# Graph attention kernel: masks built on VectorE, one copy of both output banks, node words read once a group, and mark loads issued from ScalarE's queue

## The edit

- `put` is made by VectorE, one comparison for four tiles, just before the messages of the same bank; its inputs are a negated `iota_n` and `neg_rel`. ScalarE's four distances and one ReLU a bank are gone, and `put_ready` with them.
- ScalarE copies both planes of `out_ps` (128 x 2 x 511) in one instruction; VectorE's copy of 24 rows of plane 1 and the semaphore `den_kept` are gone.
- TensorE, VectorE and ScalarE read the words of a group into registers at its bank 0 (16, 4 and 4 words), not at each bank.
- The four transfers of `mark` and that of `whole_row` are issued by ScalarE, for a group three ahead, between `second_part(n)` and `keep_out(c, 3)`. SyncE no longer issues them.

```diff
@@ -958,10 +958,10 @@
         attr_filled, attr_drained = (by_slot(n, 2) for n in ("attr_filled", "attr_drained"))
         pick_ready, q_filled, q_drained = (by_slot(n, B) for n in ("pick_ready", "q_filled", "q_drained"))
         ke_done, prod_ready, logit_done = (by_slot(n, B) for n in ("ke_done", "prod_ready", "logit_done"))
-        put_ready, msg_ready, out_done = (by_slot(n, B) for n in ("put_ready", "msg_ready", "out_done"))
-        out_kept, den_kept = (by_slot(n, B) for n in ("out_kept", "den_kept"))
-        put_dist, joined, turn_done, exp_ready, weight_ready = (sem(n) for n in (
-            "put_dist", "joined", "turn_done", "exp_ready", "weight_ready"))
+        put_msg_ready, out_done = (by_slot(n, B) for n in ("put_msg_ready", "out_done"))
+        out_kept = by_slot("out_kept", B)
+        joined, turn_done, exp_ready, weight_ready = (sem(n) for n in (
+            "joined", "turn_done", "exp_ready", "weight_ready"))
         swept_done, ends_ready, carry_ready, inflow_ready = (sem(n) for n in (
             "swept_done", "ends_ready", "carry_ready", "inflow_ready"))
         third_part, rest_ready, third_ready = (sem(n) for n in ("third_part", "rest_ready", "third_ready"))
@@ -1014,7 +1014,8 @@
                 dve.wait_ge(const_ready, 4)
                 nc.vector.tensor_copy(row_tile[:].rearrange("p (k s) -> p k s", s=S),
                                       row_band[:].rearrange("p (s k) -> p k s", k=B)).then_inc(c_b, 1)
-                dve.wait_ge(c_b, 10)
+                nc.vector.tensor_scalar(iota_n[:], iota_n[:], -1.0, None, ALU.mult).then_inc(c_b, 1)
+                dve.wait_ge(c_b, 11)
 
             @block.tensor
             def _(pe):
@@ -1079,23 +1080,11 @@
                 def load_words(n):
                     i = n.slot
                     wait_alone(sp, out_kept[B - 1], n.plus(-3).count(), passed)
-                    wait_alone(sp, den_kept[B - 1], n.plus(-3).count(), passed)
                     tiles = bass.ds(n.g * A, A)
                     sp.dma_start(neg_rel[:, i, :], neg_cols[:, tiles]).then_inc(words_in[i], 16)
                     sp.dma_start(window[:, i, :, :], spans[:, tiles].rearrange("(a w) t -> a w t", a=1)).then_inc(words_in[i], 16)
                     sp.dma_start(begun[:, i, :], joint[tiles].rearrange("(a t) -> a t", a=1).to_broadcast([P, A])
                                  ).then_inc(words_in[i], 16)
-
-                def load_marks(n):
-                    b = n.slot
-                    wait_alone(sp, peak_done, n.plus(-3).count(**BELOW), passed)
-                    tiles = marks[bass.ds(n.g * A, A)].rearrange("(k s) m e -> s k (m e)", s=S)
-                    for s in range(S):
-                        sp.dma_start(mark[s * Q:(s + 1) * Q, b, :, :].rearrange("p m e -> p (m e)"),
-                                     tiles[s].rearrange("k (a x) -> k a x", a=1).to_broadcast([B, H, 4 * P])
-                                     ).then_inc(mark_in[b], 16)
-                    sp.dma_start(whole_row[:, b, :, :], whole[:, bass.ds(n.g * A, A)].rearrange(
-                        "(a w) j -> a w j", a=1).to_broadcast([H, 2, A])).then_inc(mark_in[b], 16)
 
                 def body(n):
                     load_attr(n, 0)
@@ -1104,7 +1093,6 @@
                     load_attr(n, 1)
                     load_q(n, 1)
                     load_words(n)
-                    load_marks(n)
                     if n.is_under(NG - 2):
                         load_cols(n.plus(2))
 
@@ -1131,7 +1119,7 @@
 
             @block.tensor
             def _(pe):
-                regs = [pe.alloc_register(f"shift{j}") for j in range(S - 1)]
+                regs = [pe.alloc_register(f"shift{t}") for t in range(A)]
 
                 def bank_free(kind, n, k):
                     (last_kind, at), then = two_back(kind, n, k)
@@ -1207,19 +1195,19 @@
                     nc.tensor.transpose(weight_ps, below[:], ident[:]).then_inc(turn_done, 1)
 
                 def out_bank(c, k):
-                    pe.wait_ge(words_in[c.slot], c.landed(48))
-                    pe.sem_inc(passed, 1)
-                    later = load_starts(pe, regs, window[0:1, c.slot, 1, k * S + 1:(k + 1) * S], SP - P)
+                    if k == 0:
+                        pe.wait_ge(words_in[c.slot], c.landed(48))
+                        pe.sem_inc(passed, 1)
+                        pe.load(regs, window[0:1, c.slot, 1, :])
+                    later = [pe.snap(regs[k * S + s], min_val=0, max_val=SP - P) for s in range(1, S)]
                     columns = [slice(0, P)] + [bass.ds(at, P) for at in later]
                     wait(pe, out_kept[k - 1], c.plus(-(k == 0)).count())
-                    wait(pe, den_kept[k - 1], c.plus(-(k == 0)).count())
                     if k == 0 and not c.is_from(1):
                         for i in range(2):
                             nc.tensor.matmul(out_ps[:, i, :].rearrange("p (s e) -> p s e", e=P), blank[:],
                                              blank[:].rearrange("p (a e) -> p a e", a=1).to_broadcast([P, S, P]),
                                              start=True, stop=True)
-                    pe.wait_ge(msg_ready[k], c.count())
-                    pe.wait_ge(put_ready[k], c.count())
+                    pe.wait_ge(put_msg_ready[k], c.count())
                     msg = messages_of(c, k)
                     for s in range(S):
                         nc.tensor.matmul(out_ps[:, 0, columns[s]], msg[:, s, :], put[:, k % 2, s, :],
@@ -1277,7 +1265,7 @@
 
             @block.vector
             def _(dve):
-                first_reg = [dve.alloc_register("first_node")]
+                firsts = [dve.alloc_register(f"first_node{k}") for k in range(B)]
 
                 def picks(n, k):
                     i = n.slot
@@ -1358,7 +1346,7 @@
                     nc.vector.tensor_tensor(
                         msg.rearrange("p s (h d) -> p s h d", d=DH), msg.rearrange("p s (h d) -> p s h d", d=DH),
                         heads.rearrange("p s (h a) -> p s h a", a=1).to_broadcast([P, S, H, DH]), ALU.mult
-                    ).then_inc(msg_ready[k], 1)
+                    ).then_inc(put_msg_ready[k], 1)
 
                 def rest_of(c):
                     dve.wait_ge(third_part, c.count(2, 1))
@@ -1372,16 +1360,24 @@
                     nc.vector.tensor_tensor(third[:, :, 2, :], rest[:].rearrange("p (t h) -> p t h", h=H),
                                             third[:, :, 1, :], ALU.subtract).then_inc(third_ready, 1)
 
-                def first_of(c, k):
+                def load_firsts(c):
 
                     wait_alone(dve, words_in[c.slot], c.landed(48), passed)
-                    first, = load_starts(dve, first_reg, window[0:1, c.slot, 0, k * S:k * S + 1], N)
-                    return first
+                    dve.load(firsts, window[0:1, c.slot, 0, 0:A:S])
+
+                def first_of(k):
+                    return dve.snap(firsts[k], min_val=0, max_val=N)
+
+                def put_masks(c, k):
+                    wait(dve, out_done[k - 2], c.plus(-(k < 2)).count())
+                    nc.vector.tensor_tensor(
+                        put[:, k % 2], iota_n[:].rearrange("p (a e) -> p a e", a=1).to_broadcast([P, S, P]),
+                        neg_rel[:, c.slot, k * S:(k + 1) * S].rearrange("p (s a) -> p s a", a=1).to_broadcast([P, S, P]),
+                        ALU.is_equal)
 
                 def carry_decay(c, first):
                     dve.wait_ge(weight_ready, c.count())
                     wait(dve, out_kept[B - 1], c.plus(-1).count())
-                    wait(dve, den_kept[B - 1], c.plus(-1).count())
                     column = acc[:, :, bass.ds(first, 1)]
                     nc.vector.tensor_tensor(column, column, decay[:].rearrange("p (a o) -> p a o", o=1), ALU.mult
                                             ).then_inc(decayed, 1)
@@ -1392,12 +1388,9 @@
                         dve.wait_ge(decayed, c.count())
                     else:
                         dve.wait_ge(out_kept[k - 1], c.count())
-                        dve.wait_ge(den_kept[k - 1], c.count())
                     column = acc[:, :, bass.ds(first, 1)]
                     nc.vector.scalar_tensor_tensor(out=column, in0=column, scalar=begun[:, c.slot, k * S:k * S + 1],
                                                    in1=out_ps[:, :, 0:1], op0=ALU.mult, op1=ALU.add).then_inc(joined, 1)
-                    nc.vector.tensor_copy(acc[0:3 * H, 1, bass.ds(first + 1, SP - 1)], out_ps[0:3 * H, 1, 1:SP]
-                                          ).then_inc(den_kept[k], 1)
 
                 def body(c):
                     n, m = c.plus(1), c.plus(2)
@@ -1405,8 +1398,9 @@
                     if mid:
                         place_ends(n)
                     if old:
+                        put_masks(c, 3)
                         messages(c, 3)
-                        keep_bank(c, 2, first_of(c, 2))
```

(55 more changed lines are left out.)

## What the kernel has to compute

```python
q_dst = q[dst]
k_src = k[src]
logits = ((q_dst * k_src).sum(-1) + (q_dst * e).sum(-1)) * SCALE
m = jax.ops.segment_max(logits, dst, num_segments=n)
ex = jnp.exp(logits - m[dst])
denom = jax.ops.segment_sum(ex, dst, num_segments=n)
attn = ex / denom[dst]
messages = attn[..., None] * v[src]
out = jax.ops.segment_sum(messages, dst, num_segments=n)
```

## The kernel as it stood

| | |
|---|---|
| time, median of 3 runs (lowest to highest) | 11191.43 us (11187.28 to 11191.45) |
| the profiled execution | 11185.77 us, span 11182.8 us |
| one group of the attention stage (8004.13 to 8026.74) | 22.61 us, 202 of them |
| busy from 8000 to 9000 us | PE 89%, DVE 59%, ACT 61%, POOL 73%; granted PE clock 0.88 |
| ACT, absolute distances for `put` (L1474) | 1021.1 us, 3228 of 390 ns |
| ACT, `put` from the distances (L1477) | 509.3 us, 808 of 630 ns |
| DVE, copy of the denominators (L1399) | 546.2 us, 808 of 676 ns |
| ACT, copy of the message sums (L1505) | 480.5 us, 808 of 595 ns |
| DVE, a 128x512 f32 product (L1294) | 554.6 us, 804 of 690 ns |
| ACT, two 128x512 copies in a row (L730, L478) | 1.08 us |

### One profiled run, no edit

How to read it: one execution, slowest core, us unless ns; L and a number is a source line. 1 busy time by engine, 2 the same in 40 slices (tenths; PEclk the granted TensorE clock), 3 DMA queues, 4 the chain that set the end, 5 groups by cost and what they waited for, 6 DMA issues and landing times. The chain is left out here.

```text
span 11182.8 us, 216744 instructions
## 1 busy us (share of the span) xinstructions
PE 6896.0 (62%) x45360; PEld 5748.8 (51%) x45360; DVE 4972.0 (44%) x19346; ACT 3797.9 (34%) x9042; POOL 8344.0 (75%) x6569
## 2 busy tenths in 40 slices
PE   1444444444444444444444678888888888888887
PEld 1433334433343433344333456666666666666666
DVE  2333333333333333333333656555565555655555
ACT  1111111111111111111111146666666666666664
POOL 1888888888888888888888377777777777777771
PEclk6666666666666666666666888888888888888886
DMA  9666666666666666666666667777777777777772
GB/s 213 105 106 105 106 106 106 106 106 105 107 106 105 106 105 106 107 106 106 106 105 107 210 192 205 201 203 204 202 204 202 202 204 201 205 202 202 204 203 72
DMA packets 2266464, 1665.00 MB, mean 149 GB/s; under 512 B 763524, under 2 KB 2024262, under 8 KB 2265830
## 3 DMA queue, kind: packets, MB, share of 16 engines
q0 software_dynamic: 628992, 668.10, 35.6%
q1 hardware_dynamic: 1631218, 963.68, 30.3%
q10 hardware_dynamic: 5877, 29.94, 0.7%
HBM read 1376.17 MB, written 284.55 MB: 149 GB/s over the span
## 5 line engine op out<-in xcount | busy, mean ns | idle before, releaser
L499 POOL DMA_INDIRECT rel_sum<-sums,row x3224 | 5003.7, 1552 | 1197.7 <-issue 633.9
L1125 POOL DMA_INDIRECT kv<-kv_rows,src_idx x3232 | 3261.9, 1009 | 1208.7 <-issue 961.4
L450 PE MATMUL coef_ps<-same,spread 128*128 128x128 f32 x6448 | 1632.0, 437 | 3539.4 <-DVE spread L418 2916.4
L450 PEld LDWEIGHTS coef_ps<-same,spread 128*128 128x128 f32 x6448 | 1422.0, 325 | 3715.6 <-DVE spread L418 3071.6
L432 DVE TENSOR_TENSOR row<-moved,src_col 128x8 int32<-128x8 f32 x403 | 70.3, 174 | 3782.5 <-DMA rel_sum<-sums,row 3782.4
L478 ACT ACTIVATE sums<-sum_ps 128x512 f32<-128x512 f32 x806 | 437.6, 595 | 2888.6 <-DMA rel_sum<-sums,row 2887.3
L472 ACT ACTIVATE coef<-coef_ps 128x512 f32<-128x512 f32 x806 | 481.2, 597 | 2288.3 <-PE coef_ps L450 2288.3
L418 DVE TENSOR_SCALAR spread<-iota_n,rel_col,w_col 128x128 f32<-128x128 f32 x3224 | 1214.3, 381 | 0.0
L1225 PE MATMUL out_ps<-put,kv 128*128 128x128 f32 x6464 | 1081.3, 320 | 202.2 <-issue 133.9
L414 DVE SCALAR_TENSOR_TENSOR same<-src_bc,src_col,later 128x128 f32<-128x128 f32 x3224 | 1119.8, 347 | 177.0 <-DVE row L432 161.8
L1160 PE MATMUL ring_ps<-pick,q_win 128*128 128x128 f32 x6464 | 1092.8, 321 | 15.3 <-DMA q_win<-q_rows 12.2
(11 more groups left out here) (172 smaller groups left out, 7523.6 us busy)
## 6 DMA issues: line engine op xcount, KB each, us to landing
q_win<-q_rows SPq DMA_DIRECT2D x3232, 64.0 KB
src_bc<-src_flat SPq DMA_DIRECT2D x403, 512.0 KB, 4.2
x_win<-in_x SPq DMA_DIRECT2D x3224, 64.0 KB
rel<-rel_flat SPq DMA_DIRECT2D x202, 512.0 KB
attr<-in_edge_attr SPq DMA_DIRECT2D x804, 128.0 KB
kv<-kv_rows,src_idx POOLq DMA_INDIRECT x3232
mark<-marks SPq DMA_DIRECT2D x808, 64.0 KB
rel_sum<-sums,row POOLq DMA_INDIRECT x3224, 3.4
```

The costliest lines, as they stand in the source:

```text
L450: last = nc.tensor.matmul(coef_ps[k][:, i, :], spread[:, b, j, :], same[:, b, j, :], start=True, stop=True)
L499: pool.indirect_dma_start(out=rel_sum[r], out_offset=bass.IndirectOffsetOnAxis(ap=row[:, b, j:j + 1], axis=0), in_=sums[:, b, j, :], in_of ...
L1125: pool.indirect_dma_start(out=kv[:, 2 * i + u, j, :], out_offset=None, in_=kv_rows, in_offset=bass.IndirectOffsetOnAxis(ap=src_idx[:, i, t ...
```

## Timing with the edit

Run time went up by 8.7%.

The changed kernel takes 12159.16 us (median of 8 runs, 12137.05 to 12167.49), the kernel before in the same runs 11187.95 us (11177.52 to 11191.45): ratio 1.0867, 95% interval 1.0856 to 1.0879, so 971 us slower. It lies inside the range given, 129 us above the forecast of 12030 us. The profiled execution took 12171.87 us, span 12170.2 us.

What follows compares the result with a forecast made beforehand. TensorE, in order and 89% busy, was to wait for ScalarE's copy held up by mark loads: 3.3 us late start plus 0.9 us lower clock, 4.2 us x 202 = 840 us, giving 12030 us, 8 in 10 between 11700 and 12350.

Steps and rivals of the forecast that it cites:

- The path and the mechanism: Attention stage: mark loads on ScalarE hold up its copy of bank 3, ending 3.6 us late; TensorE's bank 0 waits.
- Both terms of its sum: Attention stage, per group: bank 0 starts 3.3 us late, plus 0.9 us for a lower clock; sum 4.2 us.
- That issues hold up an engine's instructions behind them: ScalarE's queue: it issues 64 KB loads one after the other, 0.45 us each, so mark issues delay the bank 3 copy.
- How late bank 0 starts: TensorE's output matmuls of bank 0: start 3.3 us late, after ScalarE's copy of bank 3 ends 3.6 us late.
- The clock: TensorE's eight bank 0 matmuls: lower clock after idling, 2.05 us instead of 1.06, so 0.9 us added.
- That the rest cancels: Output matmuls: two-bank copy puts 0.4 us before bank 2; node words read once give back about 0.4 us of issue gaps.
- the 21 us of gathers: POOL, attention stage: gathers take 21 us of a 22.6 us group, allowing a gain of no more than about 1.4 us.

## Review

### Why the prediction was right

The forecast was 12030 us, 8 in 10 between 11700 and 12350, slower with 0.83; measured were 12159 us. The path and the mechanism were right. Both terms of its sum came out larger than forecast, and a gain that it had set at nothing made up for more than half of that. That the time fell so near the middle of the range was in part luck.

**The main cause of the 971 us.** Five transfers for `mark` and `whole_row` are issued by ScalarE right before its copy of the last output bank. Issuing them holds its queue for 3.56 + 0.35 us, and with the gaps 4.1 us lie between the second part of the weights and that copy. TensorE can't write the next output bank before, and stands still for 4.27 us. With the loads issued by SyncE again and all else of the change kept, the kernel took 11122 us, 65 us less than before. With the loads still on ScalarE, but in front of the copy of the weights, it took 11060 us. With the loads alone moved in the kernel before, it took 12350 us, 1163 us more. So it is the place in ScalarE's order, not its queue as such and not the transfers.

**That issues hold up an engine's instructions behind them.** The prediction inferred this from loads that ScalarE's queue issued one after the other in 0.45 us each, and took as its price the 3.25 + 0.41 us that the same issues had on SyncE; no row of the kernel before showed an ACTIVATE held up. Right: the issues took 3.56 + 0.35 us on ScalarE, and the copy then started 4.1 us after the second part had ended. The Trainium skill, page "DMA: Bandwidth & Descriptors", section "Issuing engines are not separate DMA queues", says that DMAs started by several engines run on the same 16 DMA engines and that using several saves only the time to initiate them, which it calls "usually small relative to the DMA itself". The trace agrees where it has both times: a 64 KB weight load took 0.45 us to issue and 4.2 us to land. No trace has the landing of the mark loads. But small beside the DMA is not small on the path: the five issues make 3.9 us in a group of 22.6 us.

**How late bank 0 starts.** The prediction said 3.3 us later than before. In the groups shown it was 3.9: from the start of the second part to the first matmul of bank 0 it took 1.61 us before (8017.21 to 8018.82) and 5.52 us after (8511.66 to 8517.18). Over all groups the means are 1.41 and 5.55 us, 4.1 later. The prediction had allowed 3.7 us from the start of the second part to the copy, that is 3.66 us of issues and nothing between them; it took 4.44. The issues were 0.25 us longer than on SyncE, and 0.5 us are gaps around them.

**The clock.** The prediction added 0.9 us a group for a lower clock at the eight output matmuls of bank 0, and these did take 0.9 us more (1.99 us for 1.11, mean over all groups). But TensorE's busy time for the same matmuls of the whole kernel grew by 337 us, 1.7 us a group. After 4 us of standing still the granted clock was 0.50 (1.2 GHz) for the next 4.6 us, over bank 0, the next query fill and the logits, where the kernel before had 1.00. The term was too small because it counted bank 0 alone. It would have grown more, had not the matmuls of bank 3 become faster: they ran at the lower clock in 99% of the groups before and in 64% after.

**That the rest cancels.** The prediction set 0.4 us a group lost before bank 2, by the longer copy, against 0.4 us of issue gaps given back by fewer register reads. The rest was a gain: 65 us (0.3 us a group) with the loads back on SyncE, and 191 us as the difference between the move alone and the whole change. The issue gaps before the output matmuls fell by 131 us; this is put down to reading the node words once, which no run changed alone. A term that the prediction lacked gave 122 us: VectorE's 0.68 us copy no longer stands in front of the carry scans (VectorE's scans into `carry`, part of the running maximum), for which TensorE waited 236.6 us before and 115.0 after. With that copy put back the wait was 305.9. Waiting for ScalarE's copies cost 61 us more, 0.3 us a group, of which 0.2 before bank 2. With the loads on SyncE a wait of 155 us for query rows, 5.9 before, took most of what remained.

**The terms together.** TensorE's idle time before the output matmuls grew from 202.2 to 989.7 us, by 788 us: 875 more before bank 0, 47 more before bank 2, 133 less before bank 3. Its busy time grew by 337 us, and its wait for the carry scans fell by 121 us (236.6 to 115.4). This makes 1004 us; the span grew by 987 us. Per group, the prediction's 4.2 us was 3.3 for the late start and 0.9 for the clock, where 4.3 and 1.7 were measured, and nothing for the rest, which gave back 1.0. The move of the loads alone cost 1163 us, 5.8 us a group, where the prediction had 4.2 for it. (4.2 us x 202 is 848 us, not the 840 that it states.) That TensorE's order, not the 21 us of gathers, would set the pace was right: the gathers' wait for TensorE rose from 232.5 to 1270.7 us.

### What to carry to other kernels

A DMA issue is an instruction in the order of the engine that issues it: before moving one, look at which instruction stands behind it and who waits for that. An engine's low busy share does not make it a free place for issues. Here the same five issues cost 1163 us in front of a copy that released TensorE; with them moved into a stretch where ScalarE had waited for TensorE, the changed kernel was 127 us faster than the kernel before, and 63 us faster than with the issues on SyncE.

When an engine's idle time before a group is "issue" and no other engine is named, look at its own queue in the timeline.

When a stall on TensorE is to be priced, look at which matmuls run at the lower clock before and after, over all groups. Here it was not only those of the bank that came late.

### What the runs showed of the hardware

- A new wait in front of TensorE cost more than the wait: after 4 us idle the same work ran at 1.2 GHz for the next 4.6 us (24 matmuls where 42 had run), and its busy time rose by 337 us. With the loads in front of the weights the idle time before bank 0 was 1.5 us a group (304 us in all) and bank 0 ran at the lower clock in 1% of the groups, where it did in 92% after 4.3 us.
- ScalarE's copy from PSUM took 595 ns for 511 columns and 1023 ns for 1022, so the second bank costs 428 ns. VectorE's copy of the 24 rows of that bank took 676 ns.
- One 64 KB mark load takes 635 ns to issue from ScalarE (minimum 627) and 646 ns from SyncE (minimum 622); a 64 KB weight load on ScalarE's queue, whose source is not repeated over partitions, took 453 ns.
